# Fewer and reordered semaphore waits on four engines, and fewer filling products, in a fused eight-core transformer kernel

**Trace summary.** How to read it: one execution, slowest core, us unless ns; L and a number is a source line. 1 busy time by engine, 2 the same in 40 slices (tenths; PEclk the granted TensorE clock), 3 DMA queues, 4 the chain that set the end, 5 groups by cost and what they waited for, 6 DMA issues and landing times.

```text
span 303.6 us, 7618 instructions; the slowest of 8 cores (300.8 to 303.6 us)
## 1 busy us (share of the span) xinstructions
PE 277.4 (91%) x2778; PEld 172.7 (57%) x2778; DVE 226.6 (75%) x495; ACT 226.3 (75%) x424; POOL 65.0 (21%) x111
## 2 busy tenths in 40 slices
PE   8899999999999999999999989898998778979886
PEld 7766433444557775333343557474667455757676
DVE  3779999876566799899968463535548999998754
ACT  3759888978569779688996935655661899997785
POOL 8040101314003100000000600000000559674630
PEclk9979999999999999799999999999999999999999
DMA  6991000000000000000000000000000000000000
GB/s 122 232 299 65 0 3 2 2 0 2 2 2 1 1 2 2 0 2 2 2 0 3 1 2 2 1 2 0 2 0 2 1 2 0 3 2 2 1 2 18
DMA packets 3395, 6.03 MB, mean 20 GB/s; under 512 B 800, under 2 KB 2080, under 8 KB 3360
## 3 DMA queue, kind: packets, MB, share of 16 engines
q1 hardware_dynamic: 3360, 5.54, 6.8%
HBM read 5.41 MB, written 0.13 MB: 18 GB/s over the span
## 4 chain that ended last, share of the span: by engine, by line
PE 58%; DVE 27%; ACT 8%; issue 6%; POOL 0%; DVEq 0%; ACTq 0%; POOLq 0%
PE banks L1429 8%; DVE neg_max L1866 7%; DVE neg_max L1958 5%; PE banks L1316 5%; PE banks L1179 4%; PE banks L1416 4%; PE banks L1348 4%; PE banks L1375 4%; PE banks L1290 4%; PE banks L1307 3%; PE banks L1257 3%; PE banks L1211 3%; PE banks L1202 3%; DVE L0s_terms L1880 2%; PE banks L1389 2%
## 5 line engine op out<-in xcount | busy, mean ns | idle before, releaser
L1866 DVE TENSOR_REDUCE neg_max<-banks 128x2 f32<-128x1024 f32 x64 | 76.2, 1219 | 6.1 <-PE banks L1375 5.6
L1591 ACT ACTIVATE probs<-banks 128x1024 f32<-128x1024 f32 x64 | 63.0, 1022 | 8.9 <-PE banks L1416 8.4
L1179 PE MATMUL banks<-mean_weights 128*128 128x128 f32 x232 | 37.9, 294 | 2.6 <-POOL complement L1079 1.2
L1429 PE MATMUL banks<-probs,v_ones 128*32 128x256 f32 x512 | 38.0, 394 | 0.1
L1179 PEld LDWEIGHTS banks<-mean_weights 128*128 128x128 f32 x232 | 32.5, 200 | 8.9 <-issue 3.0
L1635 ACT ACTIVATE probs<-banks,neg_max_scaled,quant_scalars 128x512 f32<-128x512 f32 x32 | 24.7, 783 | 6.8 <-POOL neg_max_scaled L1147 6.6
L1582 ACT ACTIVATE probs<-banks 77x1024 f32<-77x1024 f32 x24 | 23.5, 1013 | 3.9 <-PE banks L1295 3.9
L1132 POOL TENSOR_TENSOR hidden<-hidden,out_sums 128x256 f32<-128x256 f32 x4 | 2.9, 729 | 96.9 <-ACT out_sums L1606 96.9
L1755 DVE TENSOR_REDUCE neg_max<-banks 128x8 f32<-128x616 f32 x24 | 18.2, 794 | 7.1 <-PE banks L1257 7.1
L1454 PE MATMUL banks<-identity,probs 128*128 128x128 f32 x128 | 19.0, 281 | 4.4 <-POOL probs L1154 2.3
L1154 POOL TENSOR_SCALAR probs<-probs,prob_reciprocals 128x512 f32<-128x512 f32 x32 | 21.8, 692 | 3.9 <-DVE prob_reciprocals L1966 3.8
(11 more groups left out here) (183 smaller groups left out, 578.3 us busy)
## 6 DMA issues: line engine op xcount, KB each, us to landing
weights<-weights_in SPq DMA_DIRECT2D x3, 512.0 KB, 11.6
weights<-weights_in SPq DMA_DIRECT2D x3, 256.0 KB, 8.8
weights<-weights_in SPq DMA_DIRECT2D x1, 704.0 KB, 8.3
weights<-weights_in SPq DMA_DIRECT2D x1, 448.0 KB, 9.6
weights<-weights_in SPq DMA_DIRECT2D x2, 192.0 KB, 7.6
term_rows<-term_rows_in SPq DMA_DIRECT2D x4, 96.0 KB, 4.3
weights<-weights_in SPq DMA_DIRECT2D x1, 320.0 KB, 10.7
x<-x_t SPq DMA_DIRECT2D x2, 128.0 KB, 2.8
```

The source lines that it names most:

```text
L1179: nc.tensor.matmul(banks[:, place, 0:128], mean_w[:, :], mean_w[:, :], start=True, stop=True)
L1429: i = nc.tensor.matmul(half(("pv_bank", (a, s, pair)))[VW * j:VW * j + VW, :], v_tile(a, kt)[:, GROUP * g + j, :], head_probs(args, j), st ...
L1591: nc.scalar.activation(P[:, p.place["probs", args], :].rearrange("p (e q) -> p e q", e=PAIR), banks[:, place:place + PAIR, :], ACT.Exp, sc ...
L1866: nc.vector.tensor_reduce(nmax[:, ATTENTIONS.index(a), s, u, h:h + PAIR], banks[:, place:place + PAIR, :], AX.X, ALU.max, negate=True).the ...
```

**Timings so far.**

- time, median of 3 (lowest, highest): 305.77 us (304.46, 321.31)
- the profiled execution's own time: 305.42 us
- span of its slowest core (of the others): 303.6 us (300.8 to 302.6)
- busy: PE, DVE, ACT, POOL: 277.4, 226.6, 226.3, 65.0 us
- filling products, line L1179: 37.9 us busy in 232 records
- mean granted TensorE clock, core 0: 0.989

**Task.**

```python
x = L0(x, ctx)   # pre-norm: self-attention, cross-attention, gated feed-forward, each + x
x = L1(ctx, x)   # post-norm: self-attention, cross-attention, relu feed-forward, a norm after each
x = L2(x, ctx)   # cross-attention, then norm(output + x)
x = L3(x, ctx)   # pre-norm as L0, but q, k, v and the probabilities rounded to 8 bits; gelu gate
# attention of one head:
scores = q @ k.T * scale
probs = softmax(scores)
out = probs @ v
# norm: (x - mean) * rsqrt(var + 1e-5) * gain + bias
```

**Modification.** Four things:

1. A class `Waits` stands in for the engine in `wait_ge` on TensorE, ScalarE, VectorE and GpSimd. It issues a wait only if that engine has not yet waited for the same semaphore at that count or a higher one.
2. On TensorE the helper `emptied` is split: `filled` (the filling products) stays ahead of the waits for operands, and the waits for the bank's readers follow them. All product kinds are rewritten alike; three are shown.
3. Waits are dropped by hand: `hi` and `mid` ahead of `spread` (only `lo` is left), three of four maxima ahead of `x_hi`, and the wait for the slot of `probs` ahead of both exponentials of ScalarE. ScalarE's wait for the vectors moves from its start to the first step of kind `part_hi`.
4. The planner's landing times change, which changes its counts of filling products, and the load of `head_of` moves behind two others.

```diff
-X_LOADED, WEIGHTS_LOADED, FIRST_LOADS_ISSUED = (4.9, 5.7), (6.0, 14.3), 5.5
+X_LOADED, WEIGHTS_LOADED, FIRST_LOADS_ISSUED = (3.0, 4.9), (6.9, 15.3), 5.5
...
+class Waits:
+    def __init__(self, engine):
+        self.engine, self.reached = engine, {}
+    def wait_ge(self, semaphore, count):
+        if self.reached.get(semaphore, 0) < count:
+            self.engine.wait_ge(semaphore, count)
+            self.reached[semaphore] = count
...
                 sp.dma_start(V[:, :], v_in).then_inc(vectors_loaded, 16)
-                sp.dma_start(head_of[:, :], head_in).then_inc(*mark("head_of_load", (), 16))
                 sp.dma_start(X[:, 1, :], x_in[:, 1, :]).then_inc(*mark("x_load1", 1, 16))
                 load_weights(0)
+                sp.dma_start(head_of[:, :], head_in).then_inc(*mark("head_of_load", (), 16))
...
-            def _(pe):
+            def _(tensor):
+                pe = Waits(tensor)
...
-                def emptied(step):
+                def filled(step):
                     place, read = p.spare[step]
                     if p.warm.get(step) and read:
                         pe.wait_ge(*at(*read))
                     for _ in range(p.warm.get(step, 0)):
                         nc.tensor.matmul(banks[:, place, 0:128], mean_w[:, :], mean_w[:, :], start=True, stop=True)
+
+                def emptied(step):
                     for before in p.place_before[step]:
                         pe.wait_ge(*at(*before))
...
                     elif kind == "variance":
+                        filled((kind, args))
+                        pe.wait_ge(*at("squared", args))
                         emptied((kind, args))
-                        pe.wait_ge(*at("squared", args))
...
                     elif kind == "spread":
                         a, s, w, n = args
-                        emptied((kind, args))
+                        filled((kind, args))
                         for b in range(GROUPS):
                             pe.wait_ge(*at(f"select_load{b}", ()))
-                        for part, name in enumerate(("hi", "mid", "lo")):
-                            pe.wait_ge(*at(f"{w}_{name}", (a, s)))
+                        pe.wait_ge(*at(f"{w}_lo", (a, s)))
+                        emptied((kind, args))
...
                     elif kind == "score_t":
                         a, s, g, kt = args
+                        filled((kind, args))
+                        pe.wait_ge(*at(shift_kind(a, s, g), (a, s, g)))
                         emptied((kind, args))
-                        pe.wait_ge(*at(shift_kind(a, s, g), (a, s, g)))
...
-                act.wait_ge(vectors_loaded, 16)
                 act.wait_ge(built, 4)
...
                         act.wait_ge(*at("scored_t", args))
-                        if p.place_before["probs", args]:
-                            act.wait_ge(*at(*p.place_before["probs", args]))
                         nc.scalar.activation(P[:, p.place["probs", args], :].rearrange("p (e q) -> p e q", e=PAIR),
...
-                            for e in range(GROUPS // HALVES):
-                                for u in range(TILES):
-                                    dve.wait_ge(*at("x_max", (a, s, e, u)))
+                            dve.wait_ge(*max((at("x_max", (a, s, e, u)) for e in range(GROUPS // HALVES) for u in range(TILES)),
+                                             key=lambda done: done[1]))
```

More of the change, by code:

```diff
@@ L1074, in _ @@
             @block.gpsimd
-            def _(pool):
+            def _(gpsimd):
+                pool = Waits(gpsimd)
                 nc.gpsimd.memset(mean_w[:, :], 1.0 / DM).then_inc(built, 1)
@@ L1197, in _ @@
                         n, s, src = args
-                        emptied((kind, (n, s)))
+                        filled((kind, (n, s)))
                         if n == "L0n1":
@@ L1201, in _ @@
                         wait_source(src)
+                        emptied((kind, (n, s)))
                         i = nc.tensor.matmul(half((kind, (n, s))), center[:, :], mine(X, kind, (n, s)) if n in CENTRED else source(src),
@@ L1214, in _ @@
                         a, s, src = args
-                        emptied((kind, (a, s)))
+                        filled((kind, (a, s)))
                         if a in FOLDED:
@@ L1220, in _ @@
                         wait_source(src)
+                        emptied((kind, (a, s)))
                         nc.tensor.matmul(half((kind, (a, s))), weight(f"{a}.{kind[-1]}"), source(src), start=True,
@@ L1300, in _ @@
                         if i == 0:
-                            emptied(("pv_bank", (a, s, e)))
+                            filled(("pv_bank", (a, s, e)))
                         pe.wait_ge(*at("values", (a, "c")))
                         pe.wait_ge(*at("x_exp", args))
+                        if i == 0:
+                            emptied(("pv_bank", (a, s, e)))
                         for b in range(HALVES):
@@ L1312, in _ @@
                         f, s, c, src = args
-                        emptied((kind, (f, s, c)))
+                        filled((kind, (f, s, c)))
                         arrived(f"{f}.up")
                         wait_source(src)
+                        emptied((kind, (f, s, c)))
                         nc.tensor.matmul(half((kind, (f, s, c))), weight(f"{f}.up", 128 * (c + 4 * (kind == "gate"))),
@@ L1320, in _ @@
                         if c == 0:
-                            emptied((kind, (f, s)))
+                            filled((kind, (f, s)))
                             arrived(f"{f}.down")
                         pe.wait_ge(*at("hidden", args))
+                        if c == 0:
+                            emptied((kind, (f, s)))
                         i = nc.tensor.matmul(half((kind, (f, s))), weight(f"{f}.down", 128 * c),
@@ L1334, in _ @@
                         pe.wait_ge(*at("attn_out" if a in QUANT or direct(a, g) else "attn_out_pool", args))
+                        if g == 0:
+                            emptied((kind, (a, s)))
                         i = nc.tensor.matmul(half((kind, (a, s))), weight(f"{a}.o", 128 * g),
@@ L1424, in _ @@
                         if first:
-                            emptied(("pv_bank", (a, s, pair)))
+                            filled(("pv_bank", (a, s, pair)))
                         pe.wait_ge(*at("values", (a, kt // TILES)))
                         pe.wait_ge(*at("exp", args))
+                        if first:
+                            emptied(("pv_bank", (a, s, pair)))
                         for j in range(GROUP):
@@ L1459, in _ @@
                         if turn == 0:
-                            emptied(("pv_bank", (a, u, 0)))
+                            filled(("pv_bank", (a, u, 0)))
                             for r in range(STREAMS):
@@ L1465, in _ @@
                                 pe.wait_ge(*at(int_moved(e), (a, u, n, e)))
+                        if turn == 0:
+                            emptied(("pv_bank", (a, u, 0)))
                         for kt in range(KTILES):
@@ L1499, in _ @@
                         if n == 0:
-                            emptied(("pv_bank", (a, s, 0)))
+                            filled(("pv_bank", (a, s, 0)))
                         pe.wait_ge(*at("values", (a, "c")))
                         pe.wait_ge(*at(cross_moved(s, n), args))
+                        if n == 0:
+                            emptied(("pv_bank", (a, s, 0)))
                         for g in range(PAIR * n, PAIR * n + PAIR):
@@ L1511, in _ @@
             @block.scalar
-            def _(act):
+            def _(scalar):
+                act = Waits(scalar)
                 nc.scalar.preload_act_table_set("natural_log_exp_and_others")
-                act.wait_ge(vectors_loaded, 16)
                 act.wait_ge(built, 4)
@@ L1536, in _ @@
                         dst, src = parts[:, s, 0 if w == "q" else 5, :], half((f"to_{w}", (a, s)))
+                        act.wait_ge(vectors_loaded, 16)
                         if a in BIASED:
@@ L1668, in _ @@
             @block.vector
-            def _(dve):
+            def _(vector):
+                dve = Waits(vector)
                 def integers(dst, psum, factor, tmp, w, key):
```

**Effect.** Faster: a run takes 0.5% less time than it did.

| | before | after |
|---|---|---|
| time, median (lowest, highest) | 305.77 us (304.46, 321.31) | 303.47 us (302.25, 304.01) |
| span of the slowest core; median core | 303.6; 302.3 us | 302.0; 298.9 us |
| instructions of the profiled core | 7618 | 6865 |
| separate semaphore instructions on TensorE, ScalarE, VectorE (counted in core 0's trace) | 711, 155, 115 | 131, 15, 69 |

The changed kernel takes 0.995 of the time of before (95% interval 0.9928 to 0.9972), about 1.5 us less. The ratio is taken over more executions of before than the three in the table and leaves out the slow ones of 319 to 321 us, in which the cores of a die ran at a lower clock; the 321.31 us is one.

The account below looks back on a forecast made before the run. The prediction took TensorE, busy 91% of the span, to bound most of it, so only idle time could be saved: 0 for the start and 2 us net for the waits, 305.8 - 2.0 = 303.8 us, range 301.0 to 306.3.

Parts of the forecast that it names:

- a small gain within 2%: Whole kernel: time within 2% of before, chance 0.88; faster by over 2% had 0.08, slower by over 2% 0.04.
- The term of the waits: Hand-overs on the chain: waits left out save 130 x 0.02 = 2.6 us, 2 us net after the reordering.
- the term of the planner's new numbers: Kernel start: fewer filling products, first norm up to 1.7 us earlier, counted 0 since the 704 KB load ends the gain.
- the flat 0.02 us: Each of some 130 hand-overs: one wait fewer gives back about 0.02 us, estimated as a sixth of a hand-over.
- ScalarE's 64 large exponentials: ScalarE idles 8.9 us before them, 0.14 us each, and loses one wait there; counted within the waits' saving.
- Moving the banks' waits behind the operands': TensorE hand-overs: gives some of the 2.6 us back, since a satisfied wait then stands between release and product.
- The start: Ahead of the first product: filling products fall from 15 to 9, counted 0 because product L1358 needs the 704 KB load.
- The strongest way to the other side: Hand-overs to TensorE: the bank's wait adds 0.02 us to each of 130, waits left out were hidden; 308.4 us.

**Why the prediction was right and wrong.**

The prediction was 303.8 us, a small gain within 2%, and 303.47 us was measured, 0.995 of the time of before. That the time came close is luck: two terms of the sum were mis-sized, and their errors have opposite signs. The term of the waits was 2 us and measured 3.2 us; the term of the planner's new numbers was 0 and measured a loss of about 2 us.

**The main cause.** The kernel is faster because TensorE passes far fewer separate semaphore instructions (131 in place of 711) between a release and the product that waited for it. With waits left out on TensorE alone, everything else as before, the kernel took 300.94 us, 0.9881 of the time of before (0.9861 to 0.9901; before took 304.31 us beside it), as fast as with waits left out on all four engines (0.9907) and as with the new order on top (0.9896). The change as a whole reaches only 0.995 because the planner's new numbers take about half of it back.

**Waits: right mechanism, size too small.** The prediction held that satisfied waits cost only where an engine has just been released, at about 0.02 us for each of 130 hand-overs, 2 us net. Measured, the waits left out and reordered gave 1.0% (3.2 us). The step that failed is the flat 0.02 us: where a separate instruction stood between the release and the product, leaving it out gave back about 0.1 us. The profile already showed where it is larger: the chain of before has 0.35 us of issue ahead of a cross-attention's scores, at which three semaphore instructions follow one another 0.106 us apart; it became 0.08 and 0.04 us. Other hand-overs gained 0.10 us (variance product) or nothing (VectorE and ScalarE, 0.02 us before and after). A count of instructions at each hand-over would have come closer than an average, but no such sum was made. A hint to this was at hand: the Trainium skill, page "Perfetto Trace Analysis", section "Identifying Dependency Chains", says that an instruction that waits on several engines may have EventSemaphore instructions put ahead of it for the further conditions. The trace agrees, with 711 of them on TensorE, 433 of which hold two conditions.

**Which engine: wrong.** The prediction expected ScalarE's 64 large exponentials to gain, since each lost a wait. ScalarE's idle time ahead of them was 8.9 us before and 8.8 us after, and by the times the gain was complete with the waits of ScalarE, VectorE and GpSimd as before. On cores at full clock their waits are worth 0.5 us of VectorE's path, against 2.6 us for TensorE's. The semaphore instructions of ScalarE and VectorE take 17 and 21 ns in the trace, TensorE's 51.

**Order: a cost was expected, and alone it is one.** Moving the banks' waits behind the operands', with nothing left out, took 1.0024 of the time of before (1.0004 to 1.0045). With the waits left out, the traces show two hand-overs that are 0.06 and 0.10 us shorter by it and one that is as long, and a path 0.3 us shorter on cores at full clock, but the times (0.9896 with the order, 0.9907 without) do not resolve it.

**The start: its result right, its count wrong, its reason right on half of the cores.** The prediction counted 9 filling products in place of 15 ahead of the first product; the traces show 5 in place of 12. It counted 0 us for them, since the 704 KB load ends the start anyway. By the time that holds: with these counts changed in the kernel with waits left out and reordered, it took 0.9887 of the time of before, against 0.9896 without. The reason holds on four of that kernel's eight cores. On the other four TensorE idled ahead of its first real product until that product's loads had landed, and reached the bias product 1.0 to 2.0 us after the 704 KB load (16.61 against 14.82 us on core 7). Part of why this did not lengthen the kernel may be that the load landed early in its profiled execution (14.0 to 15.2 us, against 14.7 to 15.9 us in that of the kernel without).

**What was missed: the other new numbers.** The prediction read the new landing times only as fewer filling products at the start. This is the other step that failed: a term put at nothing. The planner also put six ahead of the bias product that follows the load, 1.60 us of work on a core where TensorE no longer had to wait (a delay of 0.3 to 1.4 us by core), and three ahead of the first product with the values, 0.94 us where it had no gap. The planner's numbers alone made the kernel 0.71% slower (1.0045 to 1.0097), about 2.2 us; in the changed kernel all of them but the start's cost 1.9 us (0.9950 against 0.9887). The loss is complete by 45 us: from there to the end the changed kernel takes 249.8 us on cores at full clock, as does the kernel with the planner's numbers of before, so the PSUM banks that the planner reassigned behind 45 us cost nothing. That ahead of 45 us the filling products are the cause, and not the banks reassigned there or the later load, is what the traces suggest; it was not tried alone.

The strongest way to the other side, 308.4 us through banks' waits added to every hand-over, occurred only in small, as the 0.24% that the order costs alone; a slowdown from filling products placed elsewhere, which did, was not among the ways considered.

**What to carry to other kernels.**

Read the issue pieces of the chain one by one and count the separate semaphore instructions ahead of each product: leave out every wait that the same engine has already passed, on TensorE first. When a planner's constant changes, compare the whole of what it plans, not the line that the change is named after. Filling products must be counted against the gap that the trace shows, on every core, since one planned into a gap that isn't there delays the product behind it. And before medians over cores are compared, see on how many of them the granted clock fell in the stretch.

**What the runs showed of the hardware.**

Semaphore instructions on TensorE take 51 ns each in the trace but start 0.106 to 0.11 us apart (207.14, 207.25, 207.36 us), so three of them make a hand-over of 0.35 us. On an engine with work queued up they cost little: 580 fewer of them shortened the path by 2.6 us at full clock, 4.5 ns each.

The slowest core's first real product, 128x256 in float32, took 1.22 us in the changed kernel, against 0.60 us in the kernel before, a factor of two, while the granted clock of that stretch reads 1.00 (core 7, 0 to 7.5 us):

```profile
0.00:7.50 7.50, 5.13 (x20) 4.66 (x21) 2.11 (x8) 1.67 (x2) 6.26 (x16) 1.00 0.66 128
```

The column before the last two is the granted clock. The durations, not that column, show that TensorE ran at its lower level there; it had done 2.50 us of filling products and then idled 1.18 us for a load. Eight records of filling products on the same core, before and after the level rose:

```profile
5.89 1.91 PE L1193 MATMUL banks<-mean_weights 128*128 128x128 f32 x8
...
10.51 1.05 PE L1193 MATMUL banks<-mean_weights 128*128 128x128 f32 x8
```

The Trainium skill, page "TensorE: Matmul & The Clock Gate", Part 1, has the idle or cold state at 1.2 GHz and the busy one at 2.4 GHz; the factor of two in the durations agrees. Here the slower start cost nothing measurable: the kernel with waits left out and reordered took 0.9887 of the time of before with it and 0.9896 without.
